# A sorted-edge histogram with narrower column windows per tile, and remainders moved from TensorE and ScalarE to VectorE

## What was changed

Each block now has a group size k, a shift s and a width w in columns. Tile i of a group has its own window of w columns that begins s x i columns after the group's first; the group's bank is s(k-1) + w columns wide. Block 0 has one group of 8; blocks 1 to 13 have groups of 4 (before: 8 in blocks 1 and 2, 4 in block 3, 2 from block 4 on); blocks 14 and 15 keep groups of 2. The matmul of a tile's first part is split where its window reaches past the columns already begun. GpSimd writes the shifts with 16 small iotas, and VectorE forms a base for each tile. The remainders of x from its fifth tile on and of HW from its fourth on are subtracted by VectorE; their products with minus the identity and ScalarE's copies go. The check that decides whether a slow general path must run is rewritten, and that path (not run with these inputs) too.

```diff
-SHAPE = [(8, 8), (8, 16), (8, 24), (4, 20)] + [(2, 16)] * 2 + [(2, 20)] * 2 + [(2, 24)] * 2 + [(2, 32)] * 2 + [(2, 36)] * 4
-GROUPS = [(b * BT + i, k, w) for b, (k, w) in enumerate(SHAPE) for i in range(0, BT, k)]
+
+SHAPE = [(8, 0, 40), (4, 0, 72), (4, 8, 80), (4, 16, 88), (4, 24, 112), (4, 32, 112), (4, 32, 144), (4, 48, 136),
+         (4, 56, 152), (4, 56, 176), (4, 64, 184), (4, 72, 224), (4, 80, 216), (4, 88, 224), (2, 88, 184), (2, 96, 208)]
+
+GROUPS = [(b * BT + i, k, s * (k - 1) + w) for b, (k, s, w) in enumerate(SHAPE) for i in range(0, BT, k)]
...
-CHUNK = [BT if w <= 20 else BT // 2 for _, w in SHAPE]
+CHUNK = [BT if w <= 160 else BT // 2 for _, _, w in SHAPE]
...
         TAKE = {2: [("x", 0), ("x", 1)], 5: [("hw", 0), ("x", 2)]}
-        for t in range(3, NT):
-            TAKE[2 * t] = [("x", t)]
-        for t in range(1, 6):
-            TAKE[2 * t + 5] = TAKE.get(2 * t + 5, []) + [("hw", t)]
+        TAKE[6] = [("x", 3)]
+        for t in range(1, 3):
+            TAKE[2 * t + 5] = [("hw", t)]
...
+            for b, (k, s, _) in enumerate(SHAPE):
+                g.iota(shift[:, b * BT:(b + 1) * BT], pattern=[[0, BT // k], [s, k]], base=0, channel_multiplier=0,
+                       allow_small_or_imprecise_dtypes=True).then_inc(S["c_shift"], 1)
...
-                for g0, g1 in BY_SIZE:
-                    size, t0 = GROUPS[g0][1], GROUPS[g0][0]
-                    t1 = t0 + size * (g1 - g0)
-                    g.tensor_tensor(span[:, t0:t1].rearrange("p (g i) -> p g i", i=size),
-                                    tmax_row[:, t0:t1].rearrange("p (g i) -> p g i", i=size),
-                                    base8[0:1, g0:g1].unsqueeze(2).broadcast_to([1, g1 - g0, size]),
-                                    ALU.subtract).then_inc(S["spanned"], 1)
-                g.wait_ge(S["spanned"], len(BY_SIZE))
-                g.wait_ge(S["c_kwin"], len(BY_WINDOW) + 1)
-                g.tensor_tensor(span[:, :], span[:, :], wrow[:, :], ALU.subtract).then_inc(S["spanned"], 1)
+                g.tensor_tensor(miss[:, 0, :], tmax_row[:, :], base_t[0:1, :], ALU.subtract).then_inc(S["spanned"], 1)
+                g.tensor_tensor(miss[:, 1, :], base_t[0:1, :], tmin8[0:1, :], ALU.subtract).then_inc(S["spanned"], 1)
+                g.tensor_tensor(span[:, :], tmax_row[:, :], tmin8[0:1, :], ALU.subtract).then_inc(S["spanned"], 1)
+                g.wait_ge(S["spanned"], 1)
+                g.wait_ge(S["c_kwin"], NB + 1)
+                g.tensor_tensor(miss[:, 0, :], miss[:, 0, :], wrow[:, :], ALU.subtract).then_inc(S["spanned"], 1)
...
-            for g, (t0, size, win) in enumerate(GROUPS):
+            for g, (t0, size, _) in enumerate(GROUPS):
                 q = t0 // BT
+                step, w = SHAPE[q][1:]
...
-                        ins = pe.matmul(bank[2 + g % HB][:, 0:win * SH], statn[:, q % 3, part, t % BT, :],
-                                        moving[:, t % MR, 0:win * SH], start=part == 0 and t == t0,
-                                        stop=part == 2 and t == t0 + size - 1)
+
+                        first, fresh = (t - t0) * step, w - step if part == 0 and t > t0 and step else w
+                        for a, b in ((0, fresh), (fresh, w)):
+                            if a < b:
+                                ins = pe.matmul(bank[2 + g % HB][:, first + a:first + b], statn[:, q % 3, part, t % BT, :],
+                                                moving[:, t % MR, a:b], start=part == 0 and t == t0,
+                                                stop=part == 2 and t == t0 + size - 1)
                 ins.then_inc(S["grp_done"], 1)
...
-                                ALU.min).then_inc(S["based"], 1)
+                                ALU.min).then_inc(S["base_ready"], 1)
+                v.wait_ge(S["base_ready"], i + 1)
+                v.wait_ge(S["c_shift"], NB)
+                v.tensor_tensor(base_t[:, t0:t1].rearrange("p (g i) -> p g i", i=size),
+                                shift[:, t0:t1].rearrange("p (g i) -> p g i", i=size),
+                                base8[:, g0:g1].unsqueeze(2).broadcast_to([P, g1 - g0, size]), ALU.add)\
+                 .then_inc(S["based"], 1)
                 v.wait_ge(S["based"], i + 1)
-                link(v.tensor_tensor(col2[:, t0:t1, :].rearrange("p (g i) d -> p g i d", i=size),
-                                     combs[:, t0:t1].rearrange("p (g i) -> p g i", i=size).unsqueeze(3)
-                                     .broadcast_to([P, g1 - g0, size, 2]),
-                                     base8[:, g0:g1].unsqueeze(2).unsqueeze(3).broadcast_to([P, g1 - g0, size, 2]),
-                                     ALU.subtract))
+                link(v.tensor_tensor(col2[:, t0:t1, :], combs[:, t0:t1].unsqueeze(2).broadcast_to([P, t1 - t0, 2]),
+                                     base_t[:, t0:t1].unsqueeze(2).broadcast_to([P, t1 - t0, 2]), ALU.subtract))
...
+            def rest_use(use):
+
+                what, t = use
+                if use in TAKEN:
+                    return
+                if what == "hw":
+                    return hw_rest(t)
+                tr_rest(use, nTl[:, t % 3, :, :].rearrange("p k r -> p (k r)"), tbank(use)[:, :],
+                        nTh[:, t % 3, :, :].rearrange("p k r -> p (k r)"))
...
-                w = GROUPS[g][2] * SH
+                w = GROUPS[g][2]
                 a = adj[:, bass.ds(columns[g], w)]
                 v.tensor_tensor(a, a, bank[2 + g % HB][:, 0:w], ALU.add).then_inc(S["add_done"], 1)
...
-                w = SHAPE[t0 // BT][1] * SH
+                w = SHAPE[t0 // BT][2]
...
+            for i in range(1, len(BY_SIZE)):
+                group_bases(i)
             parts(1, 0)
             move(1)
             parts(1, 1)
-            for i in range(1, len(BY_SIZE)):
-                group_bases(i)
             x_stats((0, 1)).then_inc(S["std_req"], 1)
             onehots(2)
             parts(2, 0)
-            for c in (2, 3):
-                move(c)
+            move(2)
             parts(2, 1)
...
+                for use in ROUND.get(q, []):
+                    rest_use(use)
+                if q == 5:
+                    v.wait_ge(S["spanned"], 4)
+                    v.tensor_reduce(missm[:, :], miss[:, :, :].rearrange("p a t -> p (a t)"), AX_X, ALU.max)\
+                     .then_inc(S["spanned"], 1)
+                    v.tensor_reduce(spanm[:, :], span[:, :], AX_X, ALU.max).then_inc(S["spanned"], 1)
+                if q == 6:
+                    v.wait_ge(S["spanned"], 6)
+                    v.tensor_scalar(kwin[:, :], kwin[:, :], spanm[:, 0:1], None, ALU.is_le).then_inc(S["spanned"], 1)
+                if q == 7:
+                    v.wait_ge(S["spanned"], 7)
+                    v.tensor_reduce(nwin[:, :], kwin[:, :], AX_X, ALU.add).then_inc(S["spanned"], 1)
                 if q == 8:
-                    v.wait_ge(S["spanned"], len(BY_SIZE) + 1)
-                    v.tensor_reduce(spanm[:, :], span[:, :], AX_X, ALU.max).then_inc(S["spanned"], 1)
+                    v.wait_ge(S["spanned"], 8)
+                    v.scalar_tensor_tensor(nwin[:, :], missm[:, :], 0.0, nwin[:, :], ALU.is_gt, ALU.mult)\
+                     .then_inc(S["spanned"], 1)
                 if q == 9:
-                    v.wait_ge(S["spanned"], len(BY_SIZE) + 2)
-                    v.tensor_scalar(kwin[:, :], kwin[:, :], spanm[:, 0:1], None, ALU.is_le).then_inc(S["spanned"], 1)
-                if q == 10:
-                    v.wait_ge(S["spanned"], len(BY_SIZE) + 3)
-                    v.tensor_reduce(nwin[:, :], kwin[:, :], AX_X, ALU.add).then_inc(S["spanned"], 1)
-                if q == 11:
-                    v.wait_ge(S["spanned"], len(BY_SIZE) + 4)
-                    v.tensor_copy(nbody[:, :], nwin[:, :]).then_inc(S["nbody_done"], 1)
+                    v.wait_ge(S["spanned"], 9)
+                    v.tensor_scalar(nbody[:, :], nwin[:, :], 1.0, None, ALU.add).then_inc(S["nbody_done"], 1)
```

More of the change, by code:

```diff
@@ L33 @@
 LAST = [GROUP_OF[b * BT + BT - 1] for b in range(NB)]
-WMAX = max(w for _, w in SHAPE)
-WC = WMAX * SH
-NKW = N // WMAX + 1
+WA = max(w for _, _, w in GROUPS)
+WM = max(w for _, _, w in SHAPE)
+NKW = (NC - SH + SH - 1) // WM + 1
 MR = 16
-CHUNK = [BT if w <= 20 else BT // 2 for _, w in SHAPE]
+CHUNK = [BT if w <= 160 else BT // 2 for _, _, w in SHAPE]
 CHUNKS = [(b * BT + i, CHUNK[b]) for b in range(NB) for i in range(0, BT, CHUNK[b])]
@@ L62 @@
 BY_SIZE = runs(lambda u: u[1])
-BY_WINDOW = runs(lambda u: u[2])
 def gnn_ffn(nc, x, src, dst, edge_weight, w_gnn, bias_gnn, w_r, b_r, w_gate, b_gate, w1, w3, w2, out):
@@ L83, in gnn_ffn @@
         KB = 1024
-        adj_at = region("adj_region", 34048)
-        adj = at("adj", [P, NC + WC], F32, adj_at)
+        adj_at = region("adj_region", 34 * KB)
+        adj = at("adj", [P, NC + WA], F32, adj_at)
         xTh = at("xTh", [P, 2, K, HT * P], F32R, adj_at)
@@ L98, in gnn_ffn @@
```

(59 more changed lines are left out.)

## What the kernel has to compute

```python
xn = _layernorm(x)                                  # x: 1024 x 512
HW = xn @ W                                         # 512 x 512
msgs = edge_weight[:, None] * HW[dst]               # src, dst: 16384; dst sorted, src random
x = x + relu(segment_sum(msgs, src, 1024) + bias)
xf = _layernorm(x)
tw = _routing_weights(xf, Wr, br, Wgate, bgate)     # 16 experts of width 32, top two of four groups
for e in range(16):
    out = out + tw[:, e:e+1] * ((silu(xf @ W1[e]) * (xf @ W3[e])) @ W2[e])
x = x + out
```

## Where the time went without the edit

| engine | busy us | share of span | instructions |
|---|---|---|---|
| TensorE matmul | 200.7 | 91% | 1147 |
| TensorE weight load | 158.3 | 72% | 1147 |
| VectorE | 152.1 | 69% | 336 |
| ScalarE | 98.9 | 45% | 236 |
| GpSimd | 34.2 | 15% | 71 |

### Profiler output for the unedited kernel

How to read it: one execution, slowest core, us unless ns; L and a number is a source line. 1 busy time by engine, 2 the same in 40 slices (tenths; PEclk the granted TensorE clock), 3 DMA queues, 4 the chain that set the end, 5 groups by cost and what they waited for, 6 DMA issues and landing times.

```text
span 220.7 us, 3344 instructions
## 1 busy us (share of the span) xinstructions
PE 200.7 (91%) x1147; PEld 158.3 (72%) x1147; DVE 152.1 (69%) x336; ACT 98.9 (45%) x236; POOL 34.2 (15%) x71
## 2 busy tenths in 40 slices
PE   2444599999999998999999999999999999999993
PEld 1334486777777666888888888778886788776882
DVE  7997998999999963424236995969834896264322
ACT  7867999999877513233221002261223630132100
POOL 6520000000000005999000000490000000000000
PEclk9999999999999999999999999999999999999999
DMA  5930510000000500040000000000000002200022
GB/s 166 386 110 0 159 37 0 3 0 1 3 0 17 177 0 1 4 157 33 0 3 0 0 1 0 3 0 0 0 0 0 3 0 95 95 3 0 1 95 95
DMA packets 5969, 9.11 MB, mean 41 GB/s; under 512 B 1344, under 2 KB 1728, under 8 KB 5952
## 3 DMA queue, kind: packets, MB, share of 16 engines
q1 hardware_dynamic: 5808, 8.83, 11.9%
q10 hardware_dynamic: 144, 0.07, 0.1%
HBM read 6.80 MB, written 2.10 MB: 40 GB/s over the span
## 4 chain that ended last, share of the span: by engine, by line
PE 84%; DVE 12%; ACT 1%; issue 1%; DVEq 0%
PE bank L593 20%; PE bank L719 20%; PE bank L684 13%; PE bank L649 10%; PE bank L805 10%; PE bank L712 3%; DVE statn L935 2%; PE bank L749 2%; DVE stats L962 2%; DVE moving L983 2%; PE bank L790 1%; DVE wgl L948 1%; DVE onehot L925 1%; PE bank L619 1%; PE bank L760 1%
## 5 line engine op out<-in xcount | busy, mean ns | idle before, releaser
L684 PE MATMUL bank<-moving,statn 128*128 128x288 bf16 (+5 forms) x384 | 44.9, 263 | 5.0 <-DVE moving L983 5.0
L684 PEld LDWEIGHTS bank<-moving,statn 128*128 128x128 bf16 x384 | 30.4, 105 | 19.2 <-issue 9.2
L459 ACT ACTIVATE statn<-onehot,w_res 128x128 bf16<-128x128 bf16 x128 | 39.3, 399 | 0.7 <-DVE onehot L925 0.3
L719 PE MATMUL bank<-hwh,aTh 128*128 128x512 f32 x64 | 26.1, 407 | 1.0 <-DVE aTl L900 1.0
L900 DVE TENSOR_TENSOR aTl<-bank,aTh 128x512 fp32r<-128x512 f32 x16 | 10.5, 688 | 22.2 <-ACT aTh L388 22.2
L719 PE MATMUL bank<-hwl,aTh 128*128 128x512 f32 x64 | 25.1, 393 | 0.0
L719 PE MATMUL bank<-hwh,aTl 128*128 128x512 f32 x64 | 24.9, 390 | 0.0
L976 DVE TENSOR_TENSOR adj<-adj,bank 128x288 f32 (+5 forms) x53 | 19.3, 365 | 3.9 <-PE bank L684 2.6
L935 DVE TENSOR_TENSOR statn<-onehot,w 128x1024 bf16<-128x1024 bf16 x32 | 21.6, 682 | 0.1
L388 ACT CAST aTh<-bank 128x512 fp32r<-128x512 f32 x16 | 8.9, 587 | 23.2 <-PE bank L712 23.2
L983 DVE TENSOR_TENSOR moving<-iota_win,col 128x1152 bf16<-128x1152 bf16 (+4 forms) x25 | 16.7, 673 | 0.5 <-issue 0.5
(11 more groups left out here) (158 smaller groups left out, 381.2 us busy)
## 6 DMA issues: line engine op xcount, KB each, us to landing
x_sb<-in_x_dram SPq DMA_DIRECT2D x8, 256.0 KB, 7.4
out_dram<-y_sb SPq DMA_DIRECT2D x8, 256.0 KB, 2.0
stage<-in_L_gnn_W_dram SPq DMA_DIRECT2D x1, 1024.0 KB, 7.5
stage<-in_L_ffn_W_dram SPq DMA_DIRECT2D x1, 1024.0 KB, 5.5
biasb<-in_L_gnn_bias_dram SPq DMA_DIRECT2D x1, 256.0 KB, 5.0
dst_i<-in_dst_dram ACTq DMA_DIRECT2D x1, 64.0 KB, 2.2
src_i<-in_src_dram SPq DMA_DIRECT2D x1, 64.0 KB, 2.0
ew<-in_edge_weight_dram SPq DMA_DIRECT2D x1, 64.0 KB, 2.3
```

What stands on the lines that cost most here:

```text
L459: ins = act.activation(statn[:, b % 3, 2, i, :], onehot[:, b, i, :], ACT.Copy, scale=w_res[:, 1, b * BT + i:b * BT + i + 1])
L684: ins = pe.matmul(bank[2 + g % HB][:, 0:win * SH], statn[:, q % 3, part, t % BT, :], moving[:, t % MR, 0:win * SH], start=part == 0 and t ...
L719: ins = pe.matmul(abank(("gnn", t))[:, :], a[:, cb, s * P:(s + 1) * P], bb[:, cb, :], start=first and m == 0, stop=last and m == 2)
```

## Timing with the edit

The kernel now needs 1.3% less time.

The kernel with the change takes 221.07 us (median, 220.72 to 221.25), the kernel before 223.97 us (222.55 to 224.1): a ratio of 0.9868 with a 95% interval of 0.9824 to 0.9913, or 2.9 us less. The profiled executions are closer, 219.5 against 220.7 us of span. The reason is a stretch in which TensorE runs at half its clock near 30 us: the profiled execution of before has none, most others do.

What follows compares the result with a forecast made beforehand. It took the busiest of TensorE, VectorE and ScalarE to bound the kernel from 36 to 86 us. Between TensorE's sum of -4.2 us and VectorE's of -2.3 us it expected 3 us less, 220.9 us, range 218.4 to 223.4 us.

Steps and rivals of the forecast that it cites:

- VectorE would set the pace of blocks 7 to 14: Blocks 7 and 9 to 14 each hold a remainder: VectorE, about 4.2 us a block, passes TensorE, about 3.9.
- Three engines were nearly as full before, so the gain is what the slowest saves: 50 to 60 us: TensorE 10.00, VectorE 10.00, ScalarE 9.60 us busy; the end moves by what the busiest saves.
- ScalarE would fall off the path: ScalarE loses seven copies, all after block 7, and so leaves the path.
- TensorE's sum of -4.2 us: TensorE's histogram: blocks 3 to 15 from 29.4 to 23.7 us, splits +3.1, seven subtractions give back 7 x 0.23 us.
- the floor: TensorE's histogram matmuls below 128 columns were taken to cost 58 ns each, no less.
- 80 splits: First parts of shifted tiles split in two on TensorE: some 3.1 us added, since narrow pieces pay the floor.
- VectorE's sum of -2.3 us: VectorE: adds save 4.1 us, one-hots some 3.6; remainders put back 4.8, bases and span checks about 0.7.
- nothing of weight changes before 27 us: Start of the kernel, before 27 us: no change of weight expected, as also after 86 us.
- The way to the other side (226 us): Rival: VectorE's waits for rounding and dear narrow pieces, 6 us, outweigh the columns; 226 us; slower has chance 0.06.
- its first half: Seven remainders make VectorE wait in order for ScalarE's rounding, each holding back the next one-hots that TensorE needs.

## Review

### Why the prediction of 220.9 us was right, and which of its sums were not

The main cause of the 2.9 us: the narrower windows took 6.2 us of matmul columns off TensorE, which set the pace of the histogram, and the seven remainders given to VectorE took 2.6 to 3.3 us of that back (2.6 us by the chains of the profiled executions, 3.3 us by the medians). With the windows alone, the remainders left on TensorE and ScalarE, the kernel took 217.8 us, 6.3 us less than before; with the remainders alone 226.5 us, 2.4 us more; with both 221.07 us. With the windows alone and 5.9 us of repeated matmuls it took 223.74 us, so TensorE's columns were needed for the gain and VectorE's fewer adds alone bring nothing. VectorE's relief may have been needed as well, since before it was 29.30 of 30 us busy between 48 and 78 us; no run took only the columns away.

**VectorE would set the pace of blocks 7 to 14: right, from block 8 on.** The forecast was that a remainder in each block would bring VectorE to 4.2 us a block, above TensorE's 3.9. In the kernel after, the one-hots of blocks 9 and 14 start at 51.44 and 73.15 us in the chain, 4.34 us a block, with VectorE busy 10.00 of 10 us from 50 to 70 us. TensorE alone would take 27.44 us for blocks 8 to 14, 3.92 us each, as the kernel with the windows alone shows, and in that the remainders' products are still included.

**Three engines were nearly as full before, so the gain is what the slowest saves: right.** That is why 6.2 us of columns plus seven products of some 0.25 us brought only 1.2 us between the profiled executions, near the 1.0 us by which VectorE's busy time fell.

**ScalarE would fall off the path: right only after 48 us.** Its copies go after block 7, and before that, from 36 to 47 us, the chain of the kernel after runs mostly through its third parts and casts (2.03 us of third parts from 40.52 us on). There it was full in the kernel before as well, 10.00 of 10 us from 40 to 50 us. With the windows alone ScalarE has the same work up to there, and the chain stays with TensorE, whose slow stretch near 30 us was 1.0 us shorter in that execution. So ScalarE's place in the chain may belong to the longer slow stretch and not to the change. What it led to was one wait of TensorE, 0.53 us at 48.9 us.

**TensorE's sum of -4.2 us: mis-sized.** Two terms were too careful. It took 58 ns, the step of a matmul of 128 columns, as the floor for narrower ones. That floor isn't there: 15 matmuls of windows of 112 columns, split pieces among them, take 0.64 us, 43 ns each, and twelve at the floor would already take 0.70 us. And 80 splits were put at 3.1 us; in a kernel with 80 more of them, three more moved a group's step by 0.05 us at most and by 0.02 us or less in the wide groups, so they cost under 1 us in all. Blocks 3 to 15 fell from 29.4 to 23.2 us and not to 26.8 us, the forecast with its splits. With the products, the sum is about -7.9 us. Matmuls below 128 columns were never read in the trace of before at a steady rate; the floor was an assumption and the rest leaned on it. The Trainium skill, in TensorE: Matmul & The Clock Gate (Back-to-back issue gap), gives N/2.4 + 2.5 ns for an isolated matmul at 2.4 GHz, and about 81 ns at 128 columns in a stream of loads and matmuls. Here the stream takes 58 ns at 128 columns (0.35 us for six) and 125 ns at 288, each matmul with its own load, so the first figure fits and the second does not; the measurement decides.

**VectorE's sum of -2.3 us: right in sign, more than twice too large.** Adds gave 4.2 us (4.1 foreseen) and `moving` 3.4 us (3.6); the remainders cost 0.67 to 0.69 us each. By the rates it names, 315 and 447 ns for adds of 160 and 288 columns and 749 ns for 1152 elements of `moving`, the two savings come to 4.3 and 4.2 us and not to 4.1 and 3.6; the lower figures were nearer what was measured. The busy sum fell by 1.0 us. The other 1.9 us went into the bases, the checks and small changes of other groups, for which 0.7 us had been set down.

**That nothing of weight changes before 27 us: right, but it left the clock out.** Between about 27 and 33 us TensorE ran at half its clock in the profiled execution of the kernel after, and in most executions of both kernels the granted clock reads below 1 (20 of 23 of the kernel before, 3 of 4 of the kernel after), while it read 1.0 in the first profiled execution of before. This slow stretch costs the kernel before about 1.6 us and the kernel after at least 0.4 us. Between executions whose clock reads 1.0 the gain is 1.7 us and not 2.9 us, though that reading can hide slow products. So the time of 220.9 us was in part luck: an underrated gain on TensorE was never collected, an overrated relief of VectorE came out smaller, and up to 1.2 us came from this stretch, which no term of the forecast held.

**The way to the other side (226 us): did not come.** This was the rival by which the kernel would get slower. It needed waits for ScalarE's rounding at every remainder and dear narrow pieces. VectorE waited for a rounding only at the first of the seven, the fifth tile of x, for 1.7 us, and the pieces cost 3 to 17 ns. But its first half was half true: the remainders did hold back the one-hots, by their own 0.60 us and not by a wait.

### What to carry to other kernels

When two engines are nearly as full, work taken from the pacing one is collected only until the next one is full: a bundle of "shorten this, and move that over to the other" should be priced in its two halves, since the second can cost more than it gives (here seven operations that spared TensorE 1.7 us made the kernel 2.6 to 3.3 us slower). When the pacing engine has just been relieved and the other is nearly full, stop moving work over. Price narrow pieces from a steady run of such pieces; when none is in the trace, give the term a range instead of a floor.

### What was not expected of the hardware

Splitting a bf16 matmul in two over its columns, with the weights loaded again for each piece, cost about 3 to 17 ns a split in groups of 12 matmuls of 112 to 216 columns (three splits more moved a group from 0.63 to 0.68 us at 112 columns and from 1.06 to 1.07 us at 216).

TensorE's slow stretch came after idle time of that engine: in the kernel after it is busy 1.23 us between 10 and 20 us and 1.51 us between 24 and 28 us, and from 28 to 32 us it has a granted clock of 0.50, that is 1.2 of 2.4 GHz, back at 1.00 by 36 us. The kernel before is about as idle from 24 to 28 us (1.31 us busy in the profiled execution, which stayed at 1.00, and 1.46 us in the one that fell to 0.50), so what decides between them is left open. The record of the clock isn't always the whole story either: with the windows alone the granted clock reads 1.00 from 28 to 32 us, while the chain has the six products at the slow rate, 2.63 us against the 1.42 us of the kernel before at full clock.

```profile
28.90 2.63 PE bank L657 x6
```
